# Attention by fours of heads, with row sums from a column of ones in V and the division done with queries on the partitions

## The chip, the cores and the metric

The program runs on the 8 cores of one Trainium2 chip, each core on one of 8 sequences. The time is that of the slowest core, in microseconds (us) of device time, as the median over runs. The engines are named as in the profile: PE is TensorE, PEld its weight loads, DVE is VectorE, ACT is ScalarE, POOL is GpSimd, SP is SyncE.

## The reference, cut to what matters

A core has 512 tokens of 128 features. They pass two Mamba layers, a mixture of 8 experts, causal attention of 16 heads of 8 features with a linear bias, and the same mixture again. The attention is what changes:

```python
attn = jnp.einsum('bqhd,bkhd->bhqk', q, k) * (1.0 / jnp.sqrt(jnp.float32(D)))
bias = slopes[:, None, None] * jnp.tril(rel)
bias = jnp.where(j > i, NEG_INF, bias)
attn = jax.nn.softmax(attn + bias[None], axis=-1)
y = jnp.einsum('bhqk,bkhd->bqhd', attn, v).reshape(b, s, e)
return y @ W_proj + b_proj
```

## The kernel before

The tokens are worked on in two halves of 256 (`c` = 0 and 1), each of two blocks of 128 queries. The program of each engine is written out: a loop fixes the main steps, and the table `PLACES` says after which turn of a loop each other step runs (`("a", 0)` and `("a", 1)` are the attention of the two halves, `("f", 2)` and `("f", 3)` the two tiles of the feed-forward after it). Engines meet through semaphores only. Each engine goes through its own list in order, so an instruction that waits holds all behind it.

An attention turn `a` is one head and one block of 128 queries, 32 turns for a half. The heads go in four groups of four; a group has its four heads in the four strips of 32 partitions, and its turns are four heads of the first block, then four of the second. I call four such turns a quad. Block `qb` sees `qb + 1` blocks of keys, so a turn is 128 or 256 keys wide in the first half and 384 or 512 in the second. A turn goes through these steps:

- `pe_score` (L1022): one matmul of 32 rows, 128 to 512 columns, into one of three banks.
- `dve_max` (L1033): bias added, negative maximum of each row, in one instruction and a readout, into one of four buffers of `probs`.
- `act_exp` (L1039): the exponential in place, with the row sum accumulated (a second instruction reads it out).
- `pe_tr` (L1050): `qb + 1` transposes of 128 by 128, into one of two banks.
- `evac`: the bank is copied to `probs_T`, by ACT (L1072) on even turns, by DVE (L1074) on odd ones.
- `pe_pv` (L1090), once a quad: V (8 features of a head padded to 32) times the transposed probabilities; four heads go to the four column strips. The trace has two instructions for each such matmul.

After a group, `dve_inverse` takes reciprocals of the 8 row sums and spreads them to 32 columns a head, `pe_rx` (L1109) transposes them, `act_rr` (L1115) copies them, and `dve_yn` (L1121) multiplies the group's output by them. After a half, `pe_ao` (L1129) projects with 8 matmuls a half over the four padded groups (the trace has 16), and `dve_att_add` adds to the stream. Then follow, beside the second half's turns, the layer norm and the routing of tile 2 of the feed-forward, whose matmuls (L788 to L790, L802 to L807) begin when the attention ends.

PE issues turn by turn: the score of turn `a + 2`, the transposes of turn `a - 1`, and at every fourth turn the product with V of the quad before.

## Time and profile before

| what | value |
|---|---|
| time, median of 3 runs (range) | 476.96 us (471.41 to 486.94) |
| profiled execution, its own time | 475.2 us |
| its span on the slowest core, core 1 | 473.4 us |
| spans of the 8 cores | 466.1 to 473.4 us |
| mean granted clock of the cores | 0.812 to 0.834 |
| busy over the span | PE 356.9 us (75%), DVE 333.8 (71%), ACT 244.1 (52%), POOL 180.0 (38%) |

The granted clock is a share of 2.4 GHz; it has two levels, 1.00 (2.4 GHz) and 0.50 (1.2 GHz), and values between are means over a stretch. A timeline row begins with its start and its duration in us. Matmuls overlap in their pipeline, so the time that one costs PE is from its start to the start of the next, not its duration. "x4" is four instructions merged in one row. In a row of windows, the first number after the stretch is its length, then the busy time and the instructions of PE, PEld, DVE, ACT and POOL, the granted clock, and the share and GB/s of DMA.

### The profile page before, as it was taken

To read this page: it belongs to the slowest core of one execution; us is meant where nothing else is said; L and a number is where in the kernel's file an instruction comes from. 1 tells how busy PE (TensorE), PEld (TensorE's weight loads), DVE (VectorE), ACT (ScalarE), POOL (GpSimd) and SP (SyncE) were. 2 spreads that over 40 slices of the span, in tenths; PEclk is the share of its full clock that TensorE was granted. 3 is DMA by queue.
4 is the path that set the end of the run, shared out by engine and by line. 5 is a ranking of instruction groups with operands and counts; after the bars stand their busy time and mean duration, and the time that the engine had idled before them with its cause. 6 is when DMAs were issued, how large, how long until landed. Compare 5 with 4: busy or idle time off the path is not lost. (4 is left out here: it accounts for less than half of the span.)

```text
span 473.4 us, 6177 instructions; the slowest of 8 cores (466.1 to 473.4 us)
## 1 busy us (share of the span) xinstructions
PE 356.9 (75%) x1968; PEld 258.7 (55%) x1968; DVE 333.8 (71%) x815; ACT 244.1 (52%) x541; POOL 180.0 (38%) x143
## 2 busy tenths in 40 slices
PE   4756586359557764668389769889999999879996
PEld 3533244134234333334289669646656666779995
DVE  5566688987898779976885766564554658587662
ACT  1775665175736654242137746645545548634553
POOL 1080678442963296440235537501100000034554
PEclk9956888676978898598789989955555769998999
DMA  7000111100120010000300000000000000000000
GB/s 178 31 1 1 33 41 58 33 1 1 37 64 1 0 35 0 0 0 0 102 0 2 0 1 2 0 0 2 1 1 0 2 1 1 3 1 1 1 12 12
DMA packets 4306, 7.84 MB, mean 17 GB/s; under 512 B 425, under 2 KB 1961, under 8 KB 4274
## 3 DMA queue, kind: packets, MB, share of 16 engines
q1 hardware_dynamic: 4274, 7.45, 5.6%
q8 instruction: 16, 0.26, 0.2%
q14 instruction: 16, 0.13, 0.1%
HBM read 7.18 MB, written 0.26 MB: 16 GB/s over the span
## 5 line engine op out<-in xcount | busy, mean ns | idle before, releaser
L872 POOL TENSOR_TENSOR hidden_lo<-hidden,hidden_hi 128x512 fp32r<-128x512 f32 x44 | 57.0, 1298 | 152.1 <-ACT hidden_hi L851 152.1
L531 PE MATMUL bank<-bc_split,row_select 128*128 128x256 f32 x128 | 46.3, 456 | 66.8 <-DVE state_c L610 63.3
L601 DVE TENSOR_TENSOR_SCAN drive_then_state<-bank,drive_then_state 128x256 f32<-128x256 f32 x128 | 81.8, 700 | 21.0 <-POOL drive_then_state L591 16.2
L591 POOL TENSOR_TENSOR drive_then_state<-dtu,b_rows 128x1024 f32<-128x1024 f32 x32 | 75.5, 2361 | 49.3 <-ACT b_rows L564 48.3
L554 PE MATMUL bank<-state_c,ident 128*128 128x512 f32 x128 | 78.4, 741 | 0.0
L574 ACT ACTIVATE bank<-dt,a_neg 128x256 f32<-128x256 f32 x128 | 55.4, 466 | 38.3 <-DVE drive_then_state L601 37.9
L531 PEld LDWEIGHTS bank<-bc_split,row_select 128*128 128x128 f32 x128 | 26.3, 237 | 88.5 <-DVE state_c L610 68.4
L788 PE MATMUL bank<-ffn_xT_hi,ffn_w_hi 128*128 128x256 f32 x176 | 52.8, 300 | 0.0
L851 ACT ACTIVATE hidden_hi<-hidden 128x512 fp32r<-128x512 f32 x44 | 27.8, 631 | 47.0 <-PE bank L807 37.7
L863 DVE TENSOR_TENSOR silu_gate<-silu_gate,bank 128x512 f32<-128x512 f32 x44 | 30.1, 685 | 30.0 <-ACT silu_gate L846 29.9
L790 PE MATMUL bank<-ffn_xT_lo,ffn_w_hi 128*128 128x256 f32 x176 | 51.2, 291 | 0.0
L789 PE MATMUL bank<-ffn_xT_hi,ffn_w_lo 128*128 128x256 f32 x176 | 51.1, 290 | 0.0
L1050 PE MATMUL bank<-ident,probs 128*128 128x128 f32 x160 | 42.4, 377 | 1.1 <-ACT probs L1039 1.0
L1074 DVE COPY probs_T<-bank 128x128 f32<-128x128 f32 (+3 forms) x32 | 15.7, 490 | 33.6 <-PE bank L1050 33.6
L610 DVE TENSOR_TENSOR state_c<-drive_then_state,bank 128x1024 f32<-128x1024 f32 x32 | 38.4, 1199 | 0.6 <-PE bank L531 0.6
L1039 ACT ACTIVATE probs<-probs,neg_max 128x128 f32<-128x128 f32 (+3 forms) x64 | 35.4, 554 | 6.3 <-DVE neg_max L1033 6.0
L554 PEld LDWEIGHTS bank<-state_c,ident 128*128 128x128 f32 x128 | 28.0, 240 | 19.4 <-issue 18.5
L788 PEld LDWEIGHTS bank<-ffn_xT_hi,ffn_w_hi 128*128 128x128 f32 x176 | 34.9, 199 | 0.5 <-issue 0.4
L789 PEld LDWEIGHTS bank<-ffn_xT_hi,ffn_w_lo 128*128 128x128 f32 x176 | 35.1, 199 | 0.2 <-issue 0.2
L846 ACT ACTIVATE silu_gate<-bank 128x512 f32<-128x512 f32 x44 | 26.1, 592 | 17.3 <-PE bank L790 17.1
L790 PEld LDWEIGHTS bank<-ffn_xT_lo,ffn_w_hi 128*128 128x128 f32 x176 | 34.9, 198 | 0.0
L1022 PE MATMUL bank<-qk_parts 32*128 32x128 f32 (+3 forms) x64 | 34.5, 549 | 0.0
(189 smaller groups left out, 708.7 us busy)
## 6 DMA issues: line engine op xcount, KB each, us to landing
ffn_w_raw<-in_wffn SPq DMA_DIRECT2D x11, 384.0 KB, 3.3
w_in<-in_win SPq DMA_DIRECT2D x2, 256.0 KB, 3.5
probs<-in_wqk SPq DMA_DIRECT2D x1, 512.0 KB, 3.6
row_params<-in_rows SPq DMA_DIRECT2D x1, 396.0 KB
stream<-in_x SPq DMA_DIRECT2D x2, 128.0 KB, 3.3
w_out<-in_wout SPq DMA_DIRECT2D x1, 256.0 KB
...
```

Source lines behind the costliest of these rows:

```text
L531: m = e.matmul(bank[:, i * C:(i + 1) * C], id2[:, n:n + 1].to_broadcast([P, P]), bc[:, k % 2, :], start=True, stop=True)
L554: m = e.matmul(Y[:], ident[:], hc[:, g % 2, i, :], start=(j == 0 and i == 0), stop=(j == PAIRS - 1 and i == 1))
L574: m = e.activation(DECAY[i][:, hh * C:(hh + 1) * C], dt[:, k % 2, hh, :], ACT.Exp, scale=aneg[:, n:n + 1])
L591: e.tensor_tensor(pair[:, :, :, 1:], over_n, over_h, ALU.mult).then_inc(drive_done, 1)
L601: m = e.tensor_tensor_scan(row[:, 1:], DECAY[i][:, hh * C:(hh + 1) * C], row[:, 1:], start, ALU.mult, ALU.add)
L610: e.tensor_tensor(hc[:, g % 2].rearrange("p n (h t) -> p n h t", h=H), pair, over_h, ALU.mult).then_inc(cmul_done, 1)
L788: e.matmul(out_, w[0], xh[:, q, :], start=start, stop=False)
L789: e.matmul(out_, w[1], xh[:, q, :], start=False, stop=False)
L790: return e.matmul(out_, w[0], xl[:, q, :], start=False, stop=stop)
L872: e.tensor_tensor(hl[:, g % 2, :], hf[:, g % 3, :], f32(hh_[:, g % 2, :]), ALU.subtract).then_inc(lo_done, 1)
L1039: e.activation(pn[:, a % 4, 0:n], pn[:, a % 4, 0:n], ACT.Exp, bias=nm[:, a:a + 1], scale=-1.0, accum_out=rs[:, a:a + 1]).then_inc(aexp_don ...
L1050: m = e.transpose(TR[a % 2][:, kb * P:(kb + 1) * P], pn[:, a % 4, kb * P:(kb + 1) * P], ident[:])
```

## The change

Scores go by quads: `pe_scores` issues four matmuls one behind the other, head `g` of the group into bank `g`. `place`, `dve_max` and the widths stay. The transposes of several heads share a bank where they fit (`batches`): four heads of 128 columns, two of 256, one of 384 or 512, so that a group of the first half has 3 copies of 512 columns and one of the second half 8. Of these copies ACT makes three in four and DVE one in four. V has a one beside each head's 8 features, so that the product with V has the row sum in a ninth row; `act_exp` no longer accumulates. After a group, `act_copy_y` copies the output as it is, `pe_yq` transposes it (two transposes), and `dve_yn`, with queries on the partitions, takes the reciprocal of the 8 sums and multiplies 128 by 64 elements. After a half, `pe_yx` transposes the 128 features back (two), `act_yx` copies, and `pe_ao` needs one matmul for each block of queries, two for a half, with an unpadded weight. The steps of the table move by some turns. The diff, cut to its core:

```diff
         ("a", 0): ((0, "pe_v", 0), (1, "pe_yt", 1), (6, "pe_ax", 1), (8, "pe_qk", 1, 0), (10, "pe_qk", 1, 1),
-                   (12, "pe_qk", 1, 2), (13, "pe_qk", 1, 3), (14, "pe_rx", 0), (15, "pe_qk", 1, 4),
-                   (16, "pe_qk", 1, 5), (17, "pe_qk", 1, 6), (20, "pe_qk", 1, 7), (22, "pe_rx", 1), (24, "pe_v", 1),
-                   (28, "pe_rx", 2),),
-        ("a", 1): ((0, "pe_rx", 3), (6, "pe_ao", 0), (7, "pe_rx", 4), (9, "pe_fx", 2), (13, "pe_logits", 2),
-                   (18, "pe_rx", 5), (19, "pe_ct", 2), (30, "pe_rx", 6),),
-        ("f", 2): ((0, "pe_rx", 7), (3, "pe_ao", 1), (5, "pe_fx", 3), (6, "pe_logits", 3), (8, "pe_ct", 3),),
+                   (12, "pe_qk", 1, 2), (13, "pe_qk", 1, 3), (14, "pe_yq", 0), (17, "pe_qk", 1, 4),
+                   (18, "pe_qk", 1, 5), (19, "pe_qk", 1, 6), (21, "pe_qk", 1, 7), (22, "pe_yq", 1), (26, "pe_v", 1),
+                   (30, "pe_yq", 2),),
+        ("a", 1): ((6, "pe_yq", 3), (9, "pe_yx", 0), (11, "pe_ao", 0), (14, "pe_yq", 4), (15, "pe_fx", 2),
+                   (19, "pe_logits", 2), (22, "pe_yq", 5), (26, "pe_ct", 2), (30, "pe_yq", 6),),
+        ("f", 2): ((0, "pe_yq", 7), (1, "pe_yx", 1), (2, "pe_ao", 1), (4, "pe_fx", 3), (5, "pe_logits", 3), (7, "pe_ct", 3),),
...
-        SCORE, TR, YA = banks[0:3], banks[3:5], banks[5:7]
+        SCORE, TR, YA = banks[0:4], (banks[5], banks[4]), banks[6]
...
-            e.memset(V[:], 0.0).then_inc(att_setup, 1)
+            e.memset(V[:, :, :, :, 0:DH], 0.0).then_inc(att_setup, 1)
+            e.memset(V[:, :, :, :, DH:DH + 1], 1.0).then_inc(att_setup, 1)
+            e.memset(V[:, :, :, :, DH + 1:], 0.0).then_inc(att_setup, 1)
...
-        def pe_score(e, a):
-            c, gr, qb, g = place(a)
-            if a % PER == 0:
+        def pe_scores(e, quad):
+            c, gr, qb, _ = place(G4 * quad)
+            if quad % SC == 0:
                 e.wait_ge(parts_done, 2 * GROUPS * c + 2 * gr + 2)
-            if a == 0:
+            if quad == 0:
                 e.wait_ge(silu_done, CH * FP)
                 e.wait_ge(prod_done, CH * FP)
-            wait(e, max_done, a - 2)
-            rws = slice(32 * g, 32 * g + 32)
-            e.matmul(SCORE[a % 3][:, 0:P * (qb + 1)], qk[rws, 0, gr, qb * P:(qb + 1) * P], qk[rws, 1, gr, 0:P * (qb + 1)],
-                     start=True, stop=True).then_inc(score_done, 1)
+            for g in range(G4):
+                wait(e, max_done, G4 * (quad - 1) + g + 1)
+                rws = slice(32 * g, 32 * g + 32)
+                e.matmul(SCORE[g][:, 0:P * (qb + 1)], qk[rws, 0, gr, qb * P:(qb + 1) * P], qk[rws, 1, gr, 0:P * (qb + 1)],
+                         start=True, stop=True).then_inc(score_done, 1)
...
-            e.activation(pn[:, a % 4, 0:n], pn[:, a % 4, 0:n], ACT.Exp, bias=nm[:, a:a + 1], scale=-1.0,
-                         accum_out=rs[:, a:a + 1]).then_inc(aexp_done, 1)
+            e.activation(pn[:, a % 4, 0:n], pn[:, a % 4, 0:n], ACT.Exp, bias=nm[:, a:a + 1], scale=-1.0).then_inc(aexp_done, 1)
+        def batches():
+            out_ = []
+            for quad in range(CH * AT // G4):
+                qb = place(G4 * quad)[2]
+                step = max(1, G4 // (qb + 1))
+                out_ += [(G4 * quad + g, min(step, G4)) for g in range(0, G4, step)]
+            return out_
+        BATCHES = batches()
+        def batch_of(a):
+            return max(n for n, (first, _) in enumerate(BATCHES) if first <= a)
+        def on_act(n):
+            return n % 4 != 3
+        def evac_of(n):
...
             e.wait_ge(aexp_done, a + 1)
-            if a >= 2:
-                e.wait_ge(*evac_of(a - 2))
-            if a == 1:
-                e.wait_ge(oevac_done, CH)
+            if a == first:
+                if batch >= 2:
+                    e.wait_ge(*evac_of(batch - 2))
+                if batch == 0:
+                    e.wait_ge(s1_done, CH * FP)
+                if batch == 1:
+                    e.wait_ge(oevac_done, CH)
+            at = (a - first) * (qb + 1) * P
             for kb in range(qb + 1):
-                m = e.transpose(TR[a % 2][:, kb * P:(kb + 1) * P], pn[:, a % 4, kb * P:(kb + 1) * P], ident[:])
+                m = e.transpose(TR[batch % 2][:, at + kb * P:at + (kb + 1) * P], pn[:, a % 4, kb * P:(kb + 1) * P], ident[:])
             m.then_inc(tr_done, 1)
...
+            dst = PT[:, quad % 2, g:g + count, 0:n]
+            src = TR[batch % 2][:, 0:count * n].rearrange("p (g t) -> p g t", g=count)
...
-        def dve_inverse(e, group):
-            part = slice(PER * group, PER * (group + 1))
-            e.wait_ge(aexp_done, PER * (group + 1))
-            e.reciprocal(ri[:, part], rs[:, part]).then_inc(ri_done, 1)
+        def act_copy_y(e, group):
+            e.wait_ge(pv_done, SC * (group + 1))
+            wait(e, yn_done, group)
+            e.activation(yu, YA[:, group % 2 * C:group % 2 * C + C], ACT.Copy).then_inc(yu_done, 1)
+        def pe_yq(e, group):
+            e.wait_ge(yu_done, group + 1)
+            s2.claim(e, ("yq", group))
+            for q in range(SC):
+                m = e.transpose(s2.bank[:, q * P:(q + 1) * P], yu[:, q * P:(q + 1) * P], ident[:])
+            s2.filled(m)
+        def dve_yn(e, group):
+            c, gr = divmod(group, GROUPS)
+            s2.ready(e, ("yq", group))
+            src = s2.bank[:, 0:C].rearrange("p (q g d) -> p q g d", q=SC, g=G4)
+            e.reciprocal(ri[:], src[:, :, :, DH:DH + 1]).then_inc(ri_done, 1)
             e.wait_ge(ri_done, group + 1)
-            wait(e, rr_done, group)
-            e.tensor_copy(rx, ri[:, part].rearrange("p (q g o) -> p q g o", q=SC, o=1).to_broadcast([P, SC, G4, 32]))\
-                .then_inc(rx_done, 1)
-        def pe_rx(e, group):
-            e.wait_ge(rx_done, group + 1)
-            s2.claim(e, ("rr", group))
-            for q in range(SC):
-                m = e.transpose(s2.bank[:, q * P:(q + 1) * P], rx[:, q].rearrange("p g d -> p (g d)"), ident[:])
+            if gr == 0:
+                wait(e, yx_done, c)
+            dst = yq[:, :, gr * G4 * DH:(gr + 1) * G4 * DH].rearrange("p q (g d) -> p q g d", g=G4)
+            e.tensor_tensor(dst, src[:, :, :, 0:DH], ri[:].to_broadcast([P, SC, G4, DH]), ALU.mult).then_inc(yn_done, 1)
+        def pe_yx(e, c):
+            e.wait_ge(yn_done, GROUPS * (c + 1))
+            s2.claim(e, ("yx", c))
+            for s in range(SC):
+                m = e.transpose(s2.bank[:, s * P:(s + 1) * P], yq[:, s, :], ident[:])
             s2.filled(m)
-        def act_rr(e, group):
-            s2.ready(e, ("rr", group))
-            wait(e, yn_done, group)
-            e.activation(rr, s2.bank[:, 0:C], ACT.Copy).then_inc(rr_done, 1)
-        def dve_yn(e, group):
-            c, gr = divmod(group, GROUPS)
-            e.wait_ge(rr_done, group + 1)
-            e.wait_ge(pv_done, SC * (group + 1))
-            e.tensor_tensor(yn[:, gr, :], YA[group % 2][:, 0:C], rr, ALU.mult).then_inc(yn_done, 1)
+        def act_yx(e, c):
+            s2.ready(e, ("yx", c))
+            e.activation(yn[:], s2.bank[:, 0:C], ACT.Copy).then_inc(yx_done, 1)
         def pe_ao(e, c):
             b = scratch_of(("ao", c))
-            e.wait_ge(yn_done, GROUPS * (c + 1))
+            e.wait_ge(yx_done, c + 1)
             b.claim(e, ("ao", c))
             for s in range(SC):
-                for gr in range(GROUPS):
-                    m = e.matmul(b.bank[:, s * D:(s + 1) * D], yn[:, gr, s * P:(s + 1) * P], w_p[:, gr, :],
-                                 start=(gr == 0), stop=(gr == GROUPS - 1))
+                m = e.matmul(b.bank[:, s * D:(s + 1) * D], yn[:, s * P:(s + 1) * P], w_p, start=True, stop=True)
             b.filled(m)
...
-            for a in range(2):
-                pe_score(e, a)
+            pe_scores(e, 0)
             for a in range(CH * AT):
                 c, t = divmod(a, AT)
-                if a + 2 < CH * AT:
-                    pe_score(e, a + 2)
+                quad = a // G4
                 if a:
                     pe_tr(e, a - 1)
-                if a >= G4 and a % G4 == PV_AT:
-                    pe_pv(e, a // G4 - 1)
+                if a % G4 == 2:
+                    if quad + 1 < CH * AT // G4:
+                        pe_scores(e, quad + 1)
+                    if quad:
+                        pe_pv(e, quad - 1)
...
+                    act_copy_y(e, CH * GROUPS - 1)
```

PE, middle of the first half, before (scores L1022, transposes L1050, product with V L1090, row sums L1109):

```order
L1022 MATMUL bank<-qk_parts 128x256
L1050 MATMUL bank<-ident,probs 128x128 x2
L1022 MATMUL bank<-qk_parts 128x128
L1050 MATMUL bank<-ident,probs 128x128 x2
L1109 MATMUL bank<-ident,ffn_w_raw 128x128 x2
L1022 MATMUL bank<-qk_parts 128x128
L1050 MATMUL bank<-ident,probs 128x128 x2
L1090 MATMUL bank<-probs_T,v_padded 32x128 x4
```

PE, the same place after (scores L1023, transposes L1083, product with V L1118, output L1133):

```order
L1083 MATMUL bank<-ident,probs 128x128 x2
L1023 MATMUL bank<-qk_parts 128x128 x4
L1118 MATMUL bank<-probs_T,v_padded 32x128 x4
L1133 MATMUL bank<-ident,ffn_w_raw 128x128 x2
L1083 MATMUL bank<-ident,probs 128x128 x6
L1023 MATMUL bank<-qk_parts 128x256 x4
L1118 MATMUL bank<-probs_T,v_padded 32x128 x8
```

A score no longer stands between the transposes of every two turns; four stand together once a quad, right ahead of the product with V.

PE, in the second half, before:

```order
L1022 MATMUL bank<-qk_parts 128x384
L1050 MATMUL bank<-ident,probs 128x128 x4
L1022 MATMUL bank<-qk_parts 128x384
L1050 MATMUL bank<-ident,probs 128x128 x4
L1090 MATMUL bank<-probs_T,v_padded 32x128 x12
L1022 MATMUL bank<-qk_parts 128x384
L1050 MATMUL bank<-ident,probs 128x128 x4
L1022 MATMUL bank<-qk_parts 128x384
L1050 MATMUL bank<-ident,probs 128x128 x3
L1022 MATMUL bank<-qk_parts 128x512
```

and after:

```order
L1083 MATMUL bank<-ident,probs 128x128 x14
L1023 MATMUL bank<-qk_parts 128x384 x4
L1118 MATMUL bank<-probs_T,v_padded 32x128 x12
L1133 MATMUL bank<-ident,ffn_w_raw 128x128 x2
L1083 MATMUL bank<-ident,probs 128x128 x11
```

Up to 14 transposes now stand in a row, each turn's own waiting for its exponential.

ACT, where the attention ends, before (exponential L1039, copy of the transposes L1072, copy of the row sums' inverses L1115):

```order
L1039 ACTIVATE probs,row_sum<-probs,neg_max 128x512
L1072 ACTIVATE probs_T<-bank 128x512
L846 ACT_TABLE_LOAD
L846 ACTIVATE silu_gate<-bank 128x512 x2
L851 ACTIVATE hidden_hi<-hidden 128x512
L846 ACTIVATE silu_gate<-bank 128x512
L851 ACTIVATE hidden_hi<-hidden 128x512
L1115 ACTIVATE ffn_w_raw<-bank 128x256
```

and after (exponential L1040, copy of the transposes L1095, copy of the output L1127):

```order
L1040 ACTIVATE probs<-probs,neg_max 128x512
L1095 ACTIVATE probs_T<-bank 128x512
L1127 ACTIVATE ffn_w_raw<-bank 128x256
L844 ACT_TABLE_LOAD
L844 ACTIVATE silu_gate<-bank 128x512 x2
L849 ACTIVATE hidden_hi<-hidden 128x512
```

The last copy of the output, which waits for the last product with V, stands ahead of the table load of the feed-forward; before, `act_rr` of that group stood behind the third activation of tile 2.

## Rows read from the trace of the kernel before

**Rows 1.** Window, core 1: busy PE, PEld, DVE, ACT, POOL; granted clock; DMA.

```profile
399.00:407.00 8.00, 7.27 (x88) 4.94 (x87) 6.08 (x20) 6.78 (x18) 0.00 (x0) 1.00 0.01 2
```

**Rows 2.** Timeline of PE, core 1, first half: start, duration, instruction.

```profile
337.43 0.58 PE L1022 MATMUL bank<-qk_parts 32*128 32x256 f32 x1
337.94 0.69 PE L1050 MATMUL bank<-ident,probs 128*128 128x128 f32 x2
338.56 0.47 PE L1022 MATMUL bank<-qk_parts 32*128 32x128 f32 x1
338.96 0.69 PE L1050 MATMUL bank<-ident,probs 128*128 128x128 f32 x2
...
352.39 0.66 PE L1090 MATMUL bank<-probs_T,v_padded 128*32 128x128 f32 x8
352.97 0.68 PE L1022 MATMUL bank<-qk_parts 32*128 32x384 f32 x1
353.59 0.69 PE L1050 MATMUL bank<-ident,probs 128*128 128x128 f32 x2
```

**Rows 3.** The same, second half of the queries.

```profile
365.04 3.05 PE L1129 MATMUL bank<-ffn_w_raw,att_out_T 128*128 128x128 f32 x16
...
384.81 1.51 PE L1090 MATMUL bank<-probs_T,v_padded 128*32 128x128 f32 x24
386.25 0.68 PE L1022 MATMUL bank<-qk_parts 32*128 32x384 f32 x1
386.87 1.10 PE L1050 MATMUL bank<-ident,probs 128*128 128x128 f32 x4
387.90 0.44 PE L1022 MATMUL bank<-qk_parts 32*128 32x384 f32 x1
```

**Rows 4.** Timeline of PE, core 0, late in the attention.

```profile
390.08 0.86 PE L1090 MATMUL bank<-probs_T,v_padded 128*32 128x128 f32 x24
390.87 0.44 PE L1022 MATMUL bank<-qk_parts 32*128 32x384 f32 x1
391.24 0.66 PE L1050 MATMUL bank<-ident,probs 128*128 128x128 f32 x4
391.83 0.44 PE L1022 MATMUL bank<-qk_parts 32*128 32x384 f32 x1
```

**Rows 5.** Timeline of PE, core 1, where the attention begins.

```profile
305.31 0.33 PE L1022 MATMUL bank<-qk_parts 32*128 32x128 f32 x3
305.57 0.33 PE L994 MATMUL bank<-w_v_hi,att_xT_hi 128*128 128x128 f32 x1
```

**Rows 6.** Timeline of ACT, core 1, late in the attention.

```profile
393.76 0.71 ACT L1039 ACTIVATE probs<-probs,neg_max 128x512 f32<-128x512 f32 x1
394.37 0.19 ACT L1039 ACTIVATION_READ_ACCUMULATOR probs<-probs,neg_max 128x1 f32 x1
394.52 0.60 ACT L1072 ACTIVATE probs_T<-bank 128x512 f32<-128x512 f32 x1
395.02 0.71 ACT L1039 ACTIVATE probs<-probs,neg_max 128x512 f32<-128x512 f32 x1
```

**Rows 7.** Windows of 2 us, core 1, columns as in the first group.

```profile
368.00:370.00 2.00, 2.00 (x32) 1.40 (x31) 1.77 (x9) 0.92 (x2) 0.00 (x0) 1.00 0.03 8
...
374.00:376.00 2.00, 2.00 (x14) 1.10 (x16) 2.00 (x7) 2.00 (x7) 0.00 (x0) 0.54 0.00 0
...
388.00:390.00 2.00, 2.00 (x11) 1.23 (x11) 1.96 (x7) 0.94 (x3) 0.00 (x0) 1.00 0.00 0
```

**Rows 8.** Timeline, core 1, where the attention ends.

```profile
406.66 1.28 ACT L846 ACT_TABLE_LOAD   x1
...
409.16 0.39 PE L788 MATMUL bank<-ffn_xT_hi,ffn_w_hi 128*128 128x256 f32 x1
...
410.17 0.60 ACT L846 ACTIVATE silu_gate<-bank 128x512 f32<-128x512 f32 x1 [2.23 <-PE bank L790]
```

**Rows 9.** Timeline of POOL, core 1: the instruction behind the fill of V.

```profile
238.04 1.28 POOL L872 TENSOR_TENSOR hidden_lo<-hidden,hidden_hi 128x512 fp32r<-128x512 f32 x1 [4.51 <-ACT hidden_hi L851]
```

118 lines of the change are left out of this document (57 added, 61 removed).

## The prediction

> **What bounds the kernel now.** I read the windows first, then the timeline of PE. The attention runs on core 1 from 305.3 us [rows 5] to the first feed-forward matmul behind it at 409.2 us [rows 8], 103.9 of 473.4 us. The first half's last turns are transposed from 353.6 us [rows 2]; adding what follows them I put its end at 354.1 us, so the halves take 48.8 and 55.1 us. The reader is to see two things. First, PE has the next instruction waiting nearly always: the rows of PE's timeline carry no wait on another engine, and each begins where the one before lets it [rows 2, 3]. Secondly, its granted clock is 0.50 (1.2 GHz) in most of this stretch. It was up by 368 us, behind the sixteen matmuls of the output projection, which ran 3.05 us without a gap [rows 3, 7]; it fell again at 374 us, was up again by 388 [rows 7], and in the last stretch was 1.00, with DVE busy 6.08 and ACT 6.78 of 8 us [rows 1]. So at the lower clock PE sets the pace, and at the upper one PE, ACT and DVE are close together.
>
> **What an instruction costs PE**, from start to start. At the lower clock a score of 128, 256 or 384 columns takes 0.40, 0.51 and 0.62 us [rows 2], so 0.73 for 512. Two transposes take 0.62 [rows 2], four 1.03 [rows 3]: 0.21 each and 0.20 for the passage to the score. The product with V takes 0.58 for 8 instructions [rows 2] and 1.44 for 24 [rows 3]: 0.054 each and 0.15, hence 1.01 for 16 and 1.87 for 32. At the upper clock the score of 384 takes 0.37, four transposes 0.59, V's 24 instructions 0.79 [rows 4]; I take 0.12 a transpose, 0.11 for the passage, 0.43 for a score of 512, 1.0 for V's 32.
> A quad before is four scores, four sets of transposes and one product. First half: 4 x (0.40 + 0.41) + 0.58 = 3.8 us and 4 x (0.51 + 0.62) + 1.01 = 5.5, for four groups 37.4 of the 48.8 us; the other 11.4 are projections of q, k and v, transposes of other steps, and a wait on the layer norm. Second half: 4 x (0.62 + 0.83) + 1.44 = 7.2 and 4 x (0.73 + 1.03) + 1.87 = 8.9 at the lower clock, 4.2 and 5.1 at the upper.
>
> **Scores by fours.** Three scores that stood together let the next matmul start 0.26 us after the first at the upper clock [rows 5], where one of 384 columns alone takes 0.37 [rows 4]: each of the three lies in another strip of 32 rows, and they ran side by side. I cost four like one. Three passages from score to transposes and three back go as well. A quad is then one score, its transposes, one passage, one product: 0.40 + 4 x 0.21 + 0.20 + 0.58 = 2.0 and 0.51 + 8 x 0.21 + 0.20 + 1.01 = 3.4 in the first half, 21.7 us for four groups, 15.7 less. In the second half 4.8 and 6.2 us at the lower clock (mean 5.5 against 8.1), 2.7 and 3.5 at the upper (3.1 against 4.6). If the scores did not overlap, three more streams of 0.107 us per 128 columns would come back at the lower clock: 3.8 us in the first half, 9 in the second.
> The fourth score waits for the maximum of the quad's fourth head, because head `g` has one bank. Behind it on PE stand the product with V and the transposes of two turns, and ACT waits for those. DVE can be that far ahead, since its buffer for that turn needs only the transposes of the quad's turn before the first, or its first. I charge a little for this below.
>
> **First half: 48.8 to 35 us.** The sum on PE is 21.7 + 11.4 = 33.1; I add 2 for the new waits: gain 14. The bounds are 12 (no overlap) and 22, if the clock rose early enough that ACT paced it. From the rows of ACT for 512 columns, 0.61 and 0.50 [rows 6], and 0.10 less per 128 columns, an estimate by PE's step at the lower clock, four exponentials of 0.31, four of 0.41, 2.25 copies of 0.50 and three of 0.30 (output, q, k) are 4.9 us a group, 20 in all; with 7 of the 11.4 that is 27.
>
> **Second half: 55.1 to 41 us.** Here the clock decides. On ACT, from start to start, the exponential of 512 takes 0.61 us without its readout, the readout to the next instruction 0.15 at most, the copy 0.50 [rows 6]. For 384 I take 0.10 less. A quad before costs ACT 4 x (0.56 + 0.12) + 2 x 0.45 + 0.2 = 3.8, and after 4 x 0.56 + 3 x 0.45 + 0.2 = 3.8: the readouts that go pay for the copies that come. Each copy needs its head's transposes, 0.59 us of PE [rows 4] and, as an estimate, 0.2 for passing to PE and back, 0.2 more than the next exponential covers: 3 x 0.2 more, 4.4 us a quad, and now above PE's 3.1. At the lower clock PE has 5.5. I take the first two quads at the lower and six at the upper clock, 11.0 + 26.4, and 3.5 for the norm and routing of tile 2, which hold DVE and PE: 41, gain 14. The 3.5 is about what is left over before: of its 55.1 us some 27 were at 1.00 [rows 7, 8], room for 5.9 quads of 4.6 us, and 25 at 0.50 without the projection, room for 3.1 of 8.1; that is one quad at 1.00 more than the eight there are. With the upper clock throughout it is 8 x 4.4 + 3.5 = 38.7 (gain 16.4), with the lower 8 x 5.5 + 7 = 51 (gain 4; the 7 are the group's and tile 2's transposes, at that clock, and the same waits). I choose between them as I do because before, with fewer transposes in a us, the clock was up for about half of this stretch.
>
> **DVE.** It copies in the second half 8 times instead of 16, which by ACT's row for such a copy [rows 6] is 4 us less, and its product works on 128x64 elements instead of 128x256. It bounds nothing in the sum, so I price the gain at nothing. The reciprocal out of the bank and the small product are in no row; between a readout of one column (0.19) and a copy of 512 (0.50) [rows 6], 16 of them are 3 to 8 us, against three instructions a group that go. The end of 8 would make DVE no busier than before, and before it had a quarter of the time free at 1.00 [rows 1].
>
> **Where the attention ends.** The last copy of the output waits for the last product with V and stands ahead of ACT's table load of 1.28 us. Before, the load ran from 406.66 us, under PE's work, and the first silu began at 410.17, 1.0 us behind PE's first matmul [rows 8]. Now silu begins about 0.4 + 1.3 us behind it and a little more: +0.8. Against this the second projection is 4 instructions instead of 16 and two transposes more, about -1.3 at the upper clock on PE, which sets the pace there. Together -0.5, between -2 and +1.
>
> **V's ones.** Three fills in place of one on POOL, ahead of the feed-forward's second hidden tile, for which POOL then waits 4.51 us [rows 9]. They cover the same elements in shorter runs, and that wait hides them: nothing. Without it, two or three more instructions would be 1 to 2 us. The projection's weight is a quarter as large and is loaded long before: nothing.
>
> **Sum.** 475.2 - 14 - 14 - 0.5 = 446.7 us for the profiled execution. It lies 1.8 under the median of the three runs, whose spread is far larger; I say 448.
>
> **Rivals.** (a) *The clock stays down in the second half.* What lifted it was the dense projection [rows 3, 7], now four instructions, and PE does less in all. For it: at 374 us the clock fell without such a run behind it. Against it: transposes now stand 12 to 16 to a quad with one break. Time: 475.2 - 14 - 4 - 0.5 = 456.7, so 458. The Trainium skill (TensorE: Matmul & The Clock Gate, Part 1) has the gate follow how busy PE has been, and by it work taken off PE can cost clock; that is this rival.
> (b) *The clock is up in both halves.* With gains of 22 and 16.4 it is 436.3, so 437.
> (c) *Copying out of the banks becomes the bound.* Three copies in four stand on ACT between exponentials, each behind transposes that themselves wait while PE does scores and V. With 0.9 us lost at each, a quad of the second half costs 3.8 + 2.7 = 6.5, and it ends at 8 x 6.5 + 3.5 = 55.5, no gain; the first half keeps 14: 461, so 462. Against it: ACT had gaps enough at 1.00 [rows 1]. The Trainium skill (TensorEngine Tiling (Array Packing), PSUM Bottleneck) says that after tiling has sped up the matmuls the copy out of PSUM may become the bound; that is this rival in words.
> (d) *The scores do not run side by side*, as the change has it do: +2 and up to +9 on PE, 455 to 459. Against it stands [rows 5].
> (e) *Slower.* The low clock is carried into the feed-forward of tiles 2 and 3. From 409.2 us to the end PE has most of the 64 us, which I take to be its bound at 1.00; at 0.50 each us of it costs one more. The attention would give back its 18 us of rival (a) once 18 us of that work ran at the lower clock, and the kernel would be slower by over 2% from 28 us on, at 487. Against it: that work is dense, and the clock was up when the dense projection had run [rows 3, 7].
>
> **How the numbers follow.** The forecast has 0.45 (442 to 453), (a) 0.20 (454 to 462), (b) 0.13 (434 to 441), (c) 0.09 (457 to 466), (d) 0.05, (e) 0.02, and 0.06 for a new wait of another kind that leaves 465 to 480. The range of 8 in 10 runs from 436 to 462; below it lies half of (b), above it (e), the unnamed wait and some of (c) and of the spread of the runs. Two per cent, about what a measurement can tell from nothing, is 9.5 us: faster than 467.4 are all but (e) and most of the last: 0.92 faster, 0.06 the same, 0.02 slower.
>
> **What would show it.** In the profile after: four scores of a quad with starts a few hundredths apart; PE from the first score to the first feed-forward matmul some 76 us; about 2.0 and 3.4 us a quad in the first half where the clock is 0.50; ACT busiest in the second, with its copies waiting for transposes; first silu 1.5 to 2.2 us behind the first feed-forward matmul. The prediction is wrong if a quad of the second half takes over 6 us at 1.00, or if the fourth score waits for DVE for more than a few tenths of a us.

## The result and the profile after

The changed kernel takes 458.84 us (median of 4 runs, 458.09 to 459.26) against 477.09 for the kernel before (4 runs on the same chip): a ratio of 0.965, 95% interval 0.957 to 0.974. It is faster, by 18 us between the medians where I had said 29; the time lies in the range, near its upper end, at the figure of rival (a). Ratios, here and below, leave out runs of the kernel before that were over 1.5% longer than its fastest, here the one of 486.94 us, so they are not the quotients of the medians.

The profiled execution took 459.26 us, on core 2, with a span of 457.5. Its attention runs from 307.64 us (first scores) to 391.64 (first feed-forward matmul), 84.0 us where core 1 before took 103.9. What lies ahead of it is 2.3 us longer by chance of that core (starts lie between 302.3 and 307.6 us on the eight cores of this one execution), what lies behind 1.7. So 473.4 + 2.3 - 19.9 + 1.7 = 457.5.

**One stage, two clocks.** For the comparisons I cut each core's trace at three marks: the first scores, the first scores of 384 columns (where the second half begins on PE; the first half's last transposes end 1.9 us later on core 2), and the first feed-forward matmul. Below is core 0 of the kernel after (seven cores agree within 0.2 us), in the three stretches; the columns are stretch, length, busy time and count of each engine, granted clock, DMA.

```profile
core 0: us, PE busy (x) PEld busy (x) DVE busy (x) ACT busy (x) POOL busy (x), PEclk, DMA share, GB/s
306.20:342.60 36.40, 27.30 (x193) 18.04 (x192) 20.97 (x102) 20.88 (x52) 4.79 (x11) 0.67 0.00 1
342.60:390.80 48.20, 37.66 (x421) 26.39 (x421) 31.77 (x121) 33.22 (x67) 0.00 (x0) 0.89 0.01 2
390.80:456.70 65.90, 57.06 (x448) 55.22 (x444) 39.83 (x85) 30.48 (x53) 28.36 (x22) 0.93 0.02 5
```

The kernel before, the same three stretches on core 0 and the middle one on core 1, which the prediction worked from:

```profile
303.90:349.40 45.50, 42.91 (x193) 26.79 (x192) 24.52 (x118) 22.82 (x86) 5.07 (x11) 0.51 0.00 1
349.40:402.80 53.40, 50.66 (x432) 31.89 (x431) 37.77 (x135) 35.30 (x96) 0.00 (x0) 0.84 0.01 1
402.80:467.00 64.20, 56.75 (x458) 55.23 (x454) 39.42 (x84) 28.70 (x51) 28.40 (x22) 0.96 0.02 5
...
349.90:409.20 59.30, 56.65 (x432) 35.61 (x431) 37.78 (x135) 35.26 (x96) 0.00 (x0) 0.74 0.01 1
```

Two things are to be read. PE was busy 43 of 45.5 us of the first half and is now 27 of 36: it no longer has work waiting. And the granted clock is 0.50 or 1.00, so its mean gives the time at 0.50 (1.2 GHz) as 2 x (1 - mean) x length: before 44.6, 17.1 and 5.1 us on core 0, 30.8 in the middle on core 1; after 24.0, 10.6 and 9.2. The mean is printed to 0.01, so such a time is good to about half a us. The fall at 374 us [rows 7] was one of cores 1 and 3, almost alone: the others had 53.4 us in that stretch (core 4 54.8). Core 1 was the slowest core because of it, and the change took it away there; on six cores the attention went from some 99 to 84.7 us, 14.

**The scores run side by side.** PE's timeline of core 2 (start, busy, operation, columns, count, idle before):

```profile
307.64 0.33 PE L1023 MATMUL bank<-qk_parts 32*128 32x128 f32 x4
307.90 0.33 PE L994 MATMUL bank<-w_v_hi,att_xT_hi 128*128 128x128 f32 x1
...
313.50 0.48 PE L1023 MATMUL bank<-qk_parts 32*128 32x128 f32 x3
315.87 0.47 PE L1023 MATMUL bank<-qk_parts 32*128 32x128 f32 x1 [1.89 <-DVE neg_max L1034]
...
351.41 0.45 PE L1023 MATMUL bank<-qk_parts 32*128 32x384 f32 x4
...
355.68 0.51 PE L1023 MATMUL bank<-qk_parts 32*128 32x512 f32 x4
...
360.33 0.44 PE L1023 MATMUL bank<-qk_parts 32*128 32x384 f32 x2
363.53 0.68 PE L1023 MATMUL bank<-qk_parts 32*128 32x384 f32 x1 [2.76 <-DVE neg_max L1034]
```

Four scores let the next matmul start after 0.26 us, as three did before [rows 5]. But at two places scores of a quad wait for DVE: the fourth 1.89 us, and in the second half already the third 2.76 us. The timelines of DVE and ACT show why: DVE does a layer norm between two maxima, a chain of small operations of which most need the one before, from 359.40 to 362.78, and ACT, which was not ahead, waits too.

```profile
359.40 0.49 DVE L129 BATCH_NORM_STATS2 ffn_ln_bn<-stream 128x6 f32<-128x128 f32 x2
359.81 0.30 DVE L132 BATCH_NORM_AGGREGATE ffn_ln_mean_var<-ffn_ln_bn 128x2 f32<-128x6 f32 x2
360.14 0.17 DVE L136 TENSOR_SCALAR ffn_ln_half_var<-ffn_ln_mean_var 128x2 f32<-128x2 f32 x1
...
362.26 0.60 DVE L153 TENSOR_SCALAR ffn_normed<-stream,ffn_ln_mean_var,ffn_ln_rstd 128x128 f32<-128x128 f32 x2
362.78 0.68 DVE L1034 CUSTOM_DVE_ANT_0 probs<-bank,alibi 128x512 f32<-128x512 f32 x1
```
```profile
363.51 0.72 ACT L1040 ACTIVATE probs<-probs,neg_max 128x512 f32<-128x512 f32 x1 [3.33 <-DVE neg_max L1034]
...
367.77 0.60 ACT L1095 ACTIVATE probs_T<-bank 128x512 f32<-128x512 f32 x1 [2.45 <-PE bank L1083]
```

The list of waits of core 2 in the attention (total, times, longest) is that of a ring of three engines in which each waits for each:

```profile
PE bank L1083 <- ACT probs L1040: 11.4, 19, 1.1
DVE probs L1034 <- PE bank L1023: 10.5, 11, 3.4
ACT probs_T L1095 <- PE bank L1083: 10.2, 12, 2.4
...
ACT probs L1040 <- DVE neg_max L1034: 8.8, 10, 3.3
```

### The profile page after: what moved, and what is told of

The parts are those of the page before. It is cut to its first block and busy times, and to the rows that moved or that the text cites. A ratio compares the mean times of both kernels' runs of the same rounds, so it can differ in the third digit from the quotient of the medians.

```text
span 457.5 us, 6002 instructions; the slowest of 8 cores (452.8 to 457.5 us)
## 1 busy us (share of the span) xinstructions
PE 322.5 (70%) x1948; PEld 240.6 (53%) x1948; DVE 324.7 (71%) x786; ACT 242.3 (53%) x480; POOL 180.2 (39%) x145
## 5 line engine op out<-in xcount | busy, mean ns | idle before, releaser
L590 POOL TENSOR_TENSOR drive_then_state<-dtu,b_rows 128x1024 f32<-128x1024 f32 x32 | 75.8, 2371 | 48.4 <-ACT b_rows L563 47.4
L530 PE MATMUL bank<-bc_split,row_select 128*128 128x256 f32 x128 | 44.9, 443 | 68.1 <-DVE state_c L609 64.2
L573 ACT ACTIVATE bank<-dt,a_neg 128x256 f32<-128x256 f32 x128 | 55.4, 466 | 36.9 <-DVE drive_then_state L600 36.7
L787 PE MATMUL bank<-ffn_xT_hi,ffn_w_hi 128*128 128x256 f32 x176 | 54.4, 309 | 0.0
L788 PE MATMUL bank<-ffn_xT_hi,ffn_w_lo 128*128 128x256 f32 x176 | 52.3, 297 | 0.0
L1083 PE MATMUL bank<-ident,probs 128*128 128x128 f32 x160 | 31.8, 316 | 12.0 <-ACT probs L1040 11.4
L1040 ACT ACTIVATE probs<-probs,neg_max 128x128 f32<-128x128 f32 (+3 forms) x64 | 34.4, 556 | 9.1 <-DVE neg_max L1034 8.8
L1034 DVE CUSTOM_DVE_ANT_0 probs<-bank,alibi 128x128 f32<-128x128 f32 (+3 forms) x64 | 29.2, 486 | 10.8 <-PE bank L1023 10.5
L787 PEld LDWEIGHTS bank<-ffn_xT_hi,ffn_w_hi 128*128 128x128 f32 x176 | 36.5, 207 | 0.5 <-issue 0.4
L788 PEld LDWEIGHTS bank<-ffn_xT_hi,ffn_w_lo 128*128 128x128 f32 x176 | 36.6, 208 | 0.2 <-issue 0.2
L789 PEld LDWEIGHTS bank<-ffn_xT_lo,ffn_w_hi 128*128 128x128 f32 x176 | 36.1, 205 | 0.0
L865 DVE TENSOR_TENSOR hidden<-bank,silu_gate 128x512 f32<-128x512 f32 x44 | 30.5, 692 | 5.3 <-PE bank L789 1.6
L844 ACT ACTIVATE silu_gate<-bank 128x512 f32<-128x512 f32 x44 | 26.1, 593 | 13.9 <-PE bank L789 13.7
```

Source lines behind the costliest of these rows:

```text
L530: m = e.matmul(bank[:, i * C:(i + 1) * C], id2[:, n:n + 1].to_broadcast([P, P]), bc[:, k % 2, :], start=True, stop=True)
L573: m = e.activation(DECAY[i][:, hh * C:(hh + 1) * C], dt[:, k % 2, hh, :], ACT.Exp, scale=aneg[:, n:n + 1])
L590: e.tensor_tensor(pair[:, :, :, 1:], over_n, over_h, ALU.mult).then_inc(drive_done, 1)
L787: e.matmul(out_, w[0], xh[:, q, :], start=start, stop=False)
L788: e.matmul(out_, w[1], xh[:, q, :], start=False, stop=False)
L789: return e.matmul(out_, w[0], xl[:, q, :], start=False, stop=stop)
```

## The experiments

Each kernel was timed beside the kernel before; the sizes below are those of core 0's stretches unless a core is named, and I write them as first half / second half / rest, after: 36.4 / 48.2 / 65.9. Between kernels a median says less than the stretches, which repeat from core to core within 0.3 us where the clock does the same. The ratios say less still, since the kernel before moved from one group of experiments to the next: the third experiment has the medians and stretches of the change itself, but 0.974 where the change has 0.965.

**The two norms later**

```diff
-                   (6, "dve_att_norm", 1), (7, "dve_ax", 1),
+                   (7, "dve_att_norm", 1), (9, "dve_ax", 1),
...
-                   (13, "dve_att_add", 0), (13, "dve_ffn_norm", 2),
+                   (15, "dve_att_add", 0), (15, "dve_ffn_norm", 2),
```

> Both layer norms that DVE does in the attention are moved to just behind the maximum of a quad's fourth head (turn 6 to 7, and turn 45 to 47), the steps that use them one to two turns later. Theory A: what holds the attention up at these two places is that the fourth score of a quad waits for DVE, 1.89 and 2.76 us in the trace of the changed kernel, and the clock falls behind the second. Then the two waits fall under 0.3 us, the attention takes 3 to 6 us less than its 84.7, and the kernel is some 454 us against 458.8. Theory B: the chain of the norm, 3.4 us of small operations that each need the last, holds up ACT wherever it stands in DVE's queue, since DVE is no more than a maximum or two ahead. Then ACT still waits about 2 to 3 us at each place and the time moves by under 1.5 us.

Measured 455.37 us, ratio 0.968 (0.964 to 0.972), and 34.6 / 47.1 / 65.7: attention 3.0 us shorter on six cores, 3.9 and 1.9 on the other two. The ratio does not tell it from the change itself, the stretches do. Theory A holds for the first half (1.8 us), though one score still waits 0.7 us; in the second the time at 0.50 rose from 10.6 to 14 us, PE waits 2.3 us once for a bank that DVE has not read yet, and the gain is 1.1. Theory B has a part: ACT's longest wait for a maximum fell only from 3.3 to 1.6 us.

**The two norms cut in five pieces**

```diff
-(6, "dve_att_norm", 1)
+(4, "dve_att_norm_part", 1, 0, 4), (5, "dve_att_norm_part", 1, 4, 7), (6, "dve_att_norm_part", 1, 7, 11),
+(7, "dve_att_norm_part", 1, 11, 14), (8, "dve_att_norm_part", 1, 14, 18)
-(13, "dve_ffn_norm", 2)
+(13, "dve_ffn_norm_part", 2, 0, 4), (14, "dve_ffn_norm_part", 2, 4, 8), (15, "dve_ffn_norm_part", 2, 8, 11),
+(16, "dve_ffn_norm_part", 2, 11, 14), (17, "dve_ffn_norm_part", 2, 14, 18)
```

> The same two layer norms, cut into five pieces of two to four operations with a maximum between each piece and the next (turns 4 to 8, and 45 to 49), nothing else changed but the users of the norm, which come one to three turns later. Theory A (the fourth score's wait is the cost): like the run before, about 454 us. Theory B (the 3.4 us chain without a maximum in it is the cost): this run gains what the run before does not, 4 to 7 us, so 452 to 455, with no wait of ACT over 1.5 us near the two places. Rival: DVE, busy 324.7 us, has no room and the pieces only lengthen other waits: no change.

Measured 455.33 us, 0.968 (0.965 to 0.971), 35.1 / 47.7 / 64.8. Not better than moving them; theory B's extra gain did not come. The norm's users stand one to three turns later here; whether that took the gain away is not shown. One core had 39.2 us in the first half, with 36.9 of them at 0.50 against 23.2: the clock alone makes such a difference.

**The copy of the output behind the first silu**

```diff
-                    act_copy_y(e, CH * GROUPS - 1)
-        ("f", 2): ((1, "act_yx", 1),
+        ("f", 2): ((0, "act_copy_y", 7), (2, "act_yx", 1),
-        ("f", 2): ((0, "pe_yq", 7), (1, "pe_yx", 1), (2, "pe_ao", 1),
+        ("f", 2): ((1, "pe_yq", 7), (2, "pe_yx", 1), (3, "pe_ao", 1),
```

> The copy of the last group's output on ACT stands behind the first silu of the feed-forward, so that the table load no longer waits for the attention's last product with V, and the last three steps of the attention come one place later on PE. Theory: the first silu starts about 1.0 us behind PE's first feed-forward matmul, as before the change, instead of 1.8, and the tail of 65.85 us goes back to 64.2 to 65: 0.8 to 1.6 us less, so 457.2 to 458. Rival: the attention's last steps on DVE (the norm of tile 3) set the tail, and one place later they cost as much again: no change or +1.

DVE's last `dve_yn` goes one place later too. Measured 458.16 us, 0.974 (0.970 to 0.979), 36.4 / 48.2 / 66.0. PE's first feed-forward matmul of core 2 is at 389.05 us, and ACT's rows around it are

```profile
387.24 1.28 ACT L844 ACT_TABLE_LOAD   x1
390.07 0.60 ACT L844 ACTIVATE silu_gate<-bank 128x512 f32<-128x512 f32 x1 [1.54 <-PE bank L789]
390.56 0.38 ACT L1127 ACTIVATE ffn_w_raw<-bank 128x256 f32<-128x256 f32 x1
```

The silu comes 1.0 us behind it, as before the change, instead of 1.8, and the rest stays at 66.0. But the projection came a place later with the rest: DVE waits 1.76 us for it ahead of tile 3's norm, and PE's wait behind that norm is 4.1 us instead of 3.3. So the time does not move, as the rival had it. What the late table load costs by itself this run does not tell.

**The scores apart again**

```diff
-            for g in range(G4):
-                wait(e, max_done, G4 * (quad - 1) + g + 1)
+            wait(e, max_done, a - 3)
...
+                if a + 2 < CH * AT:
+                    pe_score(e, a + 2)
                 if a:
                     pe_tr(e, a - 1)
                 if a % G4 == 2:
-                    if quad + 1 < CH * AT // G4:
-                        pe_scores(e, quad + 1)
```

> Only the grouping of the scores is undone: one score a turn, two turns ahead, as before the change, in the four banks of the changed kernel; transposes, copies, the product with V and the normalization stay as changed. Theory: the grouping is what made PE cheaper, three scores and three passages less a quad. By the prediction's prices (0.40 and 0.51 us a score, 0.20 a passage at the lower clock) 8 quads of the first half cost PE 3 x 0.60 to 3 x 0.71 us more, 15.7 us, of which some 4 to 5 fill present waits of PE: +10, and the second half +3: 470 us. Rival: the gain came from the other parts (the row sums, copies by batches), and the grouping, which makes the fourth score wait for DVE, is worth under 3 us: 456 to 462 us.

Measured 481.3 us, 1.024 (1.008 to 1.039), 45.4 / 61.0 / 64.7:

```profile
304.60:350.00 45.40, 43.76 (x191) 26.18 (x190) 22.26 (x102) 20.63 (x51) 4.77 (x11) 0.52 0.00 1
350.00:411.00 61.00, 57.29 (x424) 34.27 (x423) 32.30 (x121) 34.61 (x69) 0.00 (x0) 0.72 0.00 1
```

The first half is that of before, 45.4 against 45.5, with PE busy 44 of it. In the second the time at 0.50 is 34 us, against 17 before. Before, cores 0 and 1 differ by 5.9 us for 13.7 more at 0.50, 0.43 us for each; by that price the second half of before would take 53.4 + 0.43 x 17.1 = 60.8 with this clock, an estimate. So the rest of the change (no row sums, copies by batches, the other normalization) is worth nothing measurable at equal clock, and the grouping is the whole gain. As it stands, that rest costs: without the grouping the kernel is slower than before, by the time at 0.50 in its second half. Which of its parts brings that, no run shows. The theory's +10 in the first half was 9; its +3 in the second was 12.8, for it left the clock out.

**Tile 3's norm in three pieces** (with the two norms later)

```diff
-(2.5, "dve_ffn_norm", 3), (5, "dve_fx", 3), (5.5, "dve_route_a", 3)
+(2.5, "dve_ffn_norm_part", 3, 0, 6), (3.5, "dve_ffn_norm_part", 3, 6, 12), (4.5, "dve_ffn_norm_part", 3, 12, 18),
+(5.5, "dve_fx", 3), (6.5, "dve_route_a", 3)
```

> On top of the norms placed as in the run with both norms later (455.4 us): the layer norm of tile 3, which stands in the feed-forward behind the attention, is cut into three pieces with a product of the hidden layer between them; the steps that use it come one place later. In the changed kernel PE waits 3.3 us at one place of the tail for DVE's product of silu and gate, which stands behind this norm, where it waited 2.7 before the change. Theory: that is what the tail lost, and cutting the norm gives 1.5 to 3 us: tail 63 to 64.3 instead of 65.7 us, 452.5 to 454 in all. Rival: PE paces the tail and has the work waiting elsewhere; the wait moves to another line and the tail stays at 65 to 66 us.

Measured 450.71 us, 0.951 (0.945 to 0.958), 34.6 / 47.1 / 61.2. The longest of PE's waits behind the attention, of before, of after and of this kernel (core 0 each):

```profile
PE bank L832 <- DVE silu_gate L863: 2.7, 1, 2.7
```
```profile
PE bank L830 <- DVE silu_gate L861: 3.8, 2, 3.3
```
```profile
PE bank L842 <- POOL hidden_lo L906: 0.9, 2, 0.6
PE bank L866 <- DVE silu_gate L897: 0.8, 2, 0.5
```
```profile
384.90:446.10 61.20, 54.90 (x448) 52.64 (x444) 39.20 (x85) 30.62 (x53) 28.42 (x22) 0.99 0.02 6
```

The 3.3 us wait goes, and the clock hardly falls: 1.2 us at 0.50 instead of 9.2. The rest is 4.5 us shorter, more than the wait and more than I expected. By the two rows of the next kernel, some 2.8 of it are the clock's (66.0 against 63.2 us, with that wait in both), and 1.7 to 2 the cut's. The wait alone does not bring the clock down: of those two cores, on which PE stands still equally long, one falls to 0.50 and the other stays at 1.00.

Cutting helps here, for products of the hidden layer stand between the pieces. The norm is also longer here than in the attention, 4.3 against 3.4 us, nearly all of it in one operation that runs beside one of POOL's (core 0 of after; such an operation takes 0.16 us elsewhere):

```profile
400.70 1.26 POOL L870 TENSOR_TENSOR hidden_lo<-hidden,hidden_hi 128x512 fp32r<-128x512 f32 x1 [1.82 <-ACT hidden_hi L849]
```
```profile
400.87 1.11 DVE L145 TENSOR_TENSOR ffn_ln_half_var_y<-ffn_ln_half_var_y,ffn_ln_rstd 128x2 f32<-128x2 f32 x1
```

It ends with POOL's, on all eight cores, and before the change one took 1.17 us in the same way. In the cut norm two such operations take 0.70 and 0.40 us.

**The copies shared evenly**

```diff
-            return n % 4 != 3
+            return n % 2 == 0
```

> The copies of the transposed probabilities go in turn to ACT and DVE instead of three of four to ACT. Theory A (the prediction's: ACT paces the second half, where it copies 24 of 32): ACT loses 8 copies of 0.48 us in the second half, and the half gets 2 to 4 us shorter: 455 to 457 us. Theory B: the second half is paced by the passages from one engine to the next and by the lower clock, ACT being busy only 2.6 of 4 us; then the copies, 0.60 us on DVE, stand ahead of maxima and wait there for transposes: no gain, up to 3 us more, 459 to 462.

Measured 461.75 us, 0.975 (0.968 to 0.981), theory B. Cores 1 and 3, second half and rest:

```profile
341.60:390.00 48.40, 37.78 (x422) 26.55 (x421) 36.27 (x131) 30.14 (x60) 0.00 (x0) 0.89 0.00 1
390.00:456.00 66.00, 57.03 (x448) 55.18 (x444) 39.88 (x85) 30.55 (x53) 28.36 (x22) 0.93 0.02 5
```
```profile
342.60:391.80 49.20, 39.03 (x422) 27.66 (x421) 36.29 (x131) 30.15 (x60) 0.00 (x0) 0.86 0.01 1
391.80:455.00 63.20, 54.34 (x447) 52.49 (x444) 39.08 (x85) 30.44 (x53) 28.36 (x22) 1.00 0.02 6
```

At the same mean clock, 0.89, the second half is 48.4 us with 3.1 us taken off ACT, against 48.2. DVE took the copies over (36.3 us busy instead of 31.8), so this run alone does not tell the load of one engine from that of the other; with the next run, where 3 us more on ACT cost 0.4, it says that ACT's load does not pace the half. Rival (c) is out: its quad of 6.5 us takes 4.3 to 4.7 in the changed kernel at 1.00. The Trainium skill (TensorEngine Tiling (Array Packing), PSUM Bottleneck) advises both engines for the copies out of PSUM; here a quarter on DVE did as well as half. Core 6 is like core 3. The other five cores had 34 instead of 24 us at 0.50 in the first half and 39 us there; that is most of the 3 us by which this kernel is slower. The second rows of the two cores show the price of the clock in the rest: 66.0 us with 9.2 at 0.50, 63.2 with none, 0.30 for each.

**The row sums read back**

```diff
+                         accum_out=rs[:, a:a + 1]).then_inc(aexp_done, 1)
```

> The exponentials sum their rows again as before the change (the sums are written and not used). This prices what the ones in V took off ACT: 64 readouts of at most 0.15 us. If ACT paced the attention it would cost 64 x 0.15 = 9.6 us; theory: ACT waits 20 us of the attention for PE's transposes and DVE's maxima, so most is hidden and it costs 1 to 3 us, 460 to 462. Rival: the readout lies on the passage from exponential to transpose, which PE waits for 45 times: 64 x 0.1 or more, 465 us and up.

Measured 463.82 us, 0.978 (0.972 to 0.985): 5.0 us over the change, above the 1 to 3 of the theory. But cores 3 and 2, first and second half each, read

```profile
304.80:341.70 36.90, 27.26 (x193) 17.93 (x192) 20.98 (x102) 23.62 (x83) 4.80 (x11) 0.68 0.00 1
341.70:393.40 51.70, 41.23 (x422) 28.42 (x421) 31.83 (x121) 36.32 (x101) 0.00 (x0) 0.80 0.01 2
```
```profile
303.60:344.80 41.20, 32.37 (x193) 21.52 (x192) 21.07 (x102) 23.80 (x83) 4.79 (x11) 0.52 0.00 1
344.80:393.40 48.60, 37.47 (x421) 26.33 (x420) 31.71 (x121) 36.22 (x100) 0.00 (x0) 0.88 0.01 1
```

Where the clock is as after the change (0.68 and 0.88 against 0.67 and 0.89), the readouts cost 0.5 us in the first half and 0.4 in the second, 3 us of ACT each. The 4.3 us between the two cores' first halves are 16 us more at 0.50, 0.27 for each; the 3.1 us between their second halves are 9 us more, 0.34 for each. So ACT's time is hidden, and an edit that leaves PE's work alone can cost 4 us through where PE's clock happens to fall.

**PE's waits filled in the first half** (with the two norms later)

```diff
+            for _ in range(3 if a < 14 else 0):
+                e.matmul(TR[batch % 2][:, at:at + P], ident[:], ident[:], start=True, stop=True)
             e.wait_ge(aexp_done, a + 1)
```

> Placed as in the run with both norms later (455.4 us; first half 34.6 us, of which some 20 at a granted clock of 0.50): in turns 0 to 13 PE makes three matmuls of 128 columns with the identity, into the part of the bank that the transposes then overwrite, while it would wait for the exponential: 42 in all, 0.12 us each at the upper clock and 0.21 at the lower. Theory (rival (b) of the prediction could be had): PE's waits at the start are what lets the clock fall, the fill keeps it at 1.00, and the first half gets 2 to 5 us shorter, 450 to 453. Rival: the clock falls all the same, or PE does not set the pace at either clock, and the fill costs 3 to 9 us: 458 to 464.

Measured 454.34 us, 0.959 (0.953 to 0.965), 33.3 / 47.7 / 66.0:

```profile
303.20:336.50 33.30, 28.13 (x279) 22.88 (x279) 20.93 (x102) 21.00 (x52) 4.82 (x11) 1.00 0.01 1
```
```profile
305.10:339.40 34.30, 29.60 (x281) 24.55 (x280) 20.92 (x102) 21.07 (x52) 4.82 (x11) 0.95 0.01 1
```

These are cores 0 and 3. On six cores the clock stays at 1.00 through the whole half, where it was 0.50 for 20.8 us, and that gives 1.3 us against the kernel with the norms later. I had mispriced the fill: one such product is two instructions of 0.12 us, so the 42 cost 10 us at 1.00, not 5. In the first two quads the scores now stand 0.3 and 0.7 us further apart; from the fourth to the fifth quad they stand 6.89 instead of 8.18 us apart, and from the fifth to the sixth, where the fill has ended, 2.83 instead of 3.77. That last gain is 0.9 us for 2.7 at 0.50. So the 1.3 us are a balance: cores 0 and 3 differ by 1.0 us for 3.4 at 0.50, 0.28 for each, by which the 20.8 us would be worth some 6 and the fill itself cost some 4.5, an estimate. The half took 33.3 us, not the 27 of rival (b); what it would take at 1.00 without the fill, 29 us by that estimate, no run shows. The Trainium skill (TensorE: Matmul & The Clock Gate, Part 1) has the gate follow how busy PE has been; this run agrees, as filled waits held it open on six cores.

**All three together**

The edits are those of the norms later, of tile 3's norm in three pieces and of the fill, as shown.

> The norms of the attention later, tile 3's norm in three pieces, and the fill of PE's waits in turns 0 to 13, together. Each alone moved a different stretch (attention 84.7 to 81.7 us; tail 65.7 to 61.2; first half 34.6 to 33.3), so by adding: attention 80.4, tail 61.2, some 449.5 us. Rival: the clock falls elsewhere in the second half or the tail and takes the fill's 1.3 us back, 451.

Measured 449.92 us, 0.948 (0.941 to 0.956), 33.3 / 47.7 / 61.2. The stretches add nearly as the theory had it (attention 81.0 for its 80.4), and nothing is given back in the rest; some of the fill's gain was lost in the second half. It beats both kernels, and is not to be told from the kernel without the fill (450.71).

**The product with V later, the scores sooner** (each on top of all three)

```diff
                 if a % G4 == 2:
                     if quad + 1 < CH * AT // G4:
                         pe_scores(e, quad + 1)
-                    if quad:
-                        pe_pv(e, quad - 1)
+                if a % G4 == 3 and quad:
+                    pe_pv(e, quad - 1)
```

> As the run of all three together, with the product with V one turn later (behind the transposes of the quad's third head) and no longer right behind the four scores. Theory: in the second half at a clock of 1.00 a quad takes 4.2 to 4.6 us, because between two sets of transposes PE makes scores and product, 0.4 + 1.0 us, which ACT cannot cover with one exponential, and waits 0.5 to 1 us a quad. Parted, these waits go: 3 to 5 us less in the attention. Rival: ACT's own work, 4 x 0.6 + 3 x 0.48 + 0.2 us a quad, is 4.0 of the 4.4, and the product comes later at the end: 0 to 1 us less, or more.

Measured 450.96 us, 0.949 (0.942 to 0.956), 33.4 / 47.3 / 61.1: no change, the rival. The product behind the scores is not the link that sets a quad's 4.4 us.

```diff
-                if a % G4 == 2:
-                    if quad + 1 < CH * AT // G4:
-                        pe_scores(e, quad + 1)
-                    if quad:
-                        pe_pv(e, quad - 1)
+                if a % G4 == 1 and quad + 1 < CH * AT // G4:
+                    pe_scores(e, quad + 1)
+                if a % G4 == 2 and quad:
+                    pe_pv(e, quad - 1)
```

> As the run of all three together, with the four scores one turn sooner (before the transposes of the quad's second head), so that scores and product are parted and DVE gets the next quad's scores one turn earlier. Theory: the chain from scores over the maximum to the exponential is what ACT and DVE wait for; with it a turn shorter the attention gets 3 to 6 us shorter. Rival: the fourth score now waits for the maximum of the head that DVE has not reached, since its buffer allows three turns of lead, and PE stands still for some tenths of a us in each of 16 quads: 2 to 6 us more.

Measured 460.8 us, 0.969 (0.960 to 0.978), 35.0 / 52.3 / 61.2: the rival again, but 11 us more where it had 2 to 6. The first score of 384 columns comes a turn sooner here, so the two halves are to be read as one: attention 87.3 instead of 81.0 us on core 0, and up to 91.8 on core 2, whose clock was 0.76 in the second half. On core 1 the scores wait for DVE in 10 places by 0.16 to 0.94 us, 3.9 us in all, where core 0 of all three together has one such wait, of 0.2; two neighbours among its rows:

```profile
365.50 0.49 PE L1064 MATMUL bank<-qk_parts 32*128 32x512 f32 x1 [0.24 <-DVE neg_max L1075]
366.93 0.55 PE L1064 MATMUL bank<-qk_parts 32*128 32x512 f32 x1 [0.94 <-DVE neg_max L1075]
```

With one bank a head, a score waits for the maximum of the same head a quad before; issued a turn sooner it holds up what stands behind it on PE.

**PE's waits filled in the second half as well**

```diff
+            for _ in range(16 if t == 2 else 0):
+                e.matmul(b.bank[:, 0:P], ident[:], ident[:], start=True, stop=True)
             e.wait_ge(ffn_ln.done, LayerNorm.STEPS * (t + 1))
...
-            for _ in range(3 if a < 14 else 0):
+            for _ in range(3 if a < 14 else 2 if 45 <= a < 56 else 0):
```

> As the run of all three together, with 16 matmuls with the identity while PE waits for tile 2's norm and two ahead of each set of transposes in turns 46 to 56, where the granted clock is 0.50 for 13 to 17 us of the second half. Theory: the clock stays at 1.00 there; by what cores of one kernel show that differ only in it, 0.25 to 0.33 us for each us at the lower clock, that is 3 to 5 us less minus what the fill costs: second half 44 to 46 us. Rival: the fill takes PE time that is not idle at 1.00, 22 x 0.12 us, and there is no net gain.

Measured 451.53 us, 0.951 (0.943 to 0.958), 33.3 / 49.2 / 61.2. A timeline of core 1, and core 0's second half:

```profile
358.10 3.84 PE L725 MATMUL bank<-ident 128*128 128x128 f32 x32 [1.23 <-DVE att_out L1191]
361.78 0.38 PE L728 MATMUL bank<-ident,ffn_normed 128*128 128x128 f32 x2
```
```profile
336.30:385.50 49.20, 40.55 (x497) 31.84 (x496) 31.59 (x121) 33.56 (x67) 0.00 (x0) 1.00 0.01 1
```

The attention now runs at 1.00 from end to end on seven cores, and its second half is 1.5 us longer. PE starts the 16 products only at 358.10, when it gets their bank and the norm is done (its last operations, on DVE, began at 356.59), so their 3.8 us stand on the path. The next two quads take 7.5 and 4.85 us instead of 8.7 and 5.8. Without these 3.8 us the half would be some 45.4 us: an upper clock throughout is worth at least 2.3 us here, an estimate from these rows that still holds the cost of the other 22 products.

## Why the prediction was right, and where it was wrong

Right: faster, by the grouping of the scores, which run side by side (rival (d) is out); undoing the grouping alone loses 22 us. V's ones cost nothing visible. The reciprocal out of the bank and the small product take 0.20 and 0.22 us a group, the lower end of my 3 to 8 us. In the second half at 1.00 the scores of successive quads lie 4.27 to 4.65 us apart (351.41, 355.68, 360.33), where I had worked out 4.4. The first silu came 1.8 us behind PE's first feed-forward matmul, as forecast. Rival (e) did not come: the rest ran 9 of 66 us at 0.50.

Wrong in size, by the prediction's own marks on core 2 (the first half's last transposes end about 345.3 us):

- **First half: 37.7 us, not 35.** The step that failed is "I add 2 for the new waits". The norm alone makes the fourth score wait 1.89 us, and moving it gave 1.8 back. Under it lies a wrong reason: I summed PE's instructions at 0.50 as if PE paced the half. PE was busy only 27 of 36 us, and a us at 0.50 costs 0.27 to 0.28, not the 0.43 of before. The ring of scores, maximum, exponential, transposes and copy, with the projections' own passages between engines, paces it, PE's time being a part of it; and the clock was at 0.50 for 24.0 of 36.4 us (20.8 on core 2), not throughout. That the sum came near is luck.
- **Second half: 46.3 us, not 41.** Eight quads at 4.4 are 35.2. The three periods that hold tile 2's norm and routing took 10.1, 6.1 and 5.9 us, 8.9 more than 13.2, where I had 3.5 and 2.2 for two quads at the lower clock: 3.2 short. The other 2.2 I put down to the end, which the sum did not have: the last quad's last copy and its product with V have nothing beside them, and PE waits 0.88 us for the copy just ahead of 390.63. "The 3.5 is about what is left over before" was the mistake. What a 3.4 us norm on DVE costs depends on how far DVE is ahead: before, PE waited 0.4 us for that norm; after, all three engines stood.
- **The rest: +1.7 us, not -0.5.** The tail hangs on tile 3's norm on DVE: PE's wait behind it grew from 2.7 to 3.3 us, and the time at 0.50 from 5.1 to 9.2, which at 0.30 us each is 1.2 of the 1.7. Whether the late silu cost its +0.8 the copy behind the silu does not settle. The -1.3 for the shorter projection is there in part: core 4 before had the rest nearly all at 1.00.

```profile
405.40:468.10 62.70, 55.20 (x457) 53.68 (x454) 39.22 (x84) 28.58 (x51) 28.37 (x22) 0.99 0.02 6
```

  Core 3 with the copies shared evenly, whose program behind the attention is that of the changed kernel, has 63.2 us with PE busy 54.3. PE does 0.9 us less and waits 1.4 more. The sum had the first and not the second: a projection done sooner gains nothing while PE then waits for the norm.
- **Rival (a)**, 458 us, gave nearly the measured time for a reason that did not hold: the clock was at 0.50 for 10.6 of 48.2 us in the second half, not throughout. **Rival (b)** did not come either, with 24.0 us at 0.50 in the first. And of the two conditions by which I said the prediction would be wrong, one came: no quad took over 6 us outside the norm and routing, but the fourth score did wait, 1.89 us in the first half, and in the second it stood behind a third that waited 2.76, not a few tenths.

Open is why the clock falls at different places on cores that run the same code. The runs show what it costs, 0.43 us for each at 0.50 where PE paces (before) and 0.27 to 0.34 where it doesn't; they don't let me forecast where it falls.
